# A fused four-layer conditional kernel: the fourth score chunk moved behind layer 1, the clip and add of layer 1 done in one go, GpSimd's weights held back

**Trace summary.** How to read it: one execution, slowest core, us unless ns; L and a number is a source line. 1 busy time by engine, 2 the same in 40 slices (tenths; PEclk the granted TensorE clock), 3 DMA queues, 4 the chain that set the end, 5 groups by cost and what they waited for, 6 DMA issues and landing times.

```text
span 365.2 us, 9346 instructions
## 1 busy us (share of the span) xinstructions
PE 292.1 (80%) x3981; PEld 225.8 (62%) x3981; DVE 245.2 (67%) x356; ACT 200.8 (55%) x278; POOL 146.4 (40%) x133
## 2 busy tenths in 40 slices
PE   4769966496869986998789988989899697868565
PEld 3536854282756875587648765877588466755343
DVE  0234696942798689758975899599958975693030
ACT  2404166623474696459545975596559636672122
POOL 8220314528442195218530773185318721460030
PEclk9858675658998998699869988987899887698899
DMA  6989877987754779467945796679477937000601
GB/s 200 361 198 209 194 193 166 225 136 170 171 146 117 144 213 206 120 121 202 228 125 89 201 222 172 125 207 225 127 133 181 197 116 146 18 2 10 138 13 57
DMA packets 61983, 56.80 MB, mean 156 GB/s; under 512 B 26760, under 2 KB 47160, under 8 KB 61814
## 3 DMA queue, kind: packets, MB, share of 16 engines
q1 hardware_dynamic: 61686, 55.99, 65.3%
q0 software_dynamic: 256, 0.22, 0.2%
HBM read 17.79 MB, written 8.92 MB: 73 GB/s over the span
## 4 chain that ended last, share of the span: by engine, by line
PE 34%; DVE 25%; issue 16%; POOL 11%; SPq 5%; ACT 5%; DMA 3%; ACTq 0%; POOLq 0%; DVEq 0%
POOL rest L474 6%; DVE row_max L739 5%; SPq L289 5%; PE psum L1015 5%; DVE x L788 4%; PE psum L1045 4%; DVE row_sum L749 4%; PE psum L999 4%; PE psum L1095 4%; DVE z L742 4%; PE psum L1065 4%; PE psum L1070 3%; ACT z L583 3%; DVE y L786 3%; POOL z L467 2%
## 5 line engine op out<-in xcount | busy, mean ns | idle before, releaser
L594 ACT ACTIVATE diag<-z_t 32x512 f32<-32x512 f32 x128 | 98.1, 766 | 29.4 <-DVE z_t L759 25.8
L467 POOL TENSOR_TENSOR z<-z,row_inv 128x512 f32<-128x512 f32 x32 | 34.3, 1074 | 145.3 <-DVE row_inv L752 134.6
L999 PE MATMUL psum<-gram 98*32 98x32 bf16 x2048 | 59.7, 307 | 5.1 <-DVE z L742 3.1
L999 PEld LDWEIGHTS psum<-gram 98*32 98x32 bf16 x2048 | 57.3, 218 | 10.4 <-issue 6.8
L1015 PE MATMUL psum<-diag,keys_v 128*16 128x128 f32 x1024 | 40.0, 310 | 13.7 <-ACT diag L594 13.7
L583 ACT ACTIVATE z<-z 128x512 f32<-128x512 f32 x32 | 24.7, 772 | 37.7 <-DVE z L742 37.1
L1015 PEld LDWEIGHTS psum<-diag,keys_v 128*16 128x16 f32 x1024 | 29.1, 116 | 26.1 <-ACT diag L594 14.6
L1055 PE MATMUL psum<-x,w_mod 128*128 128x256 f32 x128 | 39.5, 476 | 5.4 <-DVE x L779 5.4
L771 DVE COPY o_rows<-psum 128x512 f32<-128x512 f32 x32 | 33.2, 1037 | 11.7 <-PE psum L1015 11.7
L759 DVE STREAM_TRANSPOSE z_t<-z 128x512 f32<-128x512 f32 x32 | 35.4, 1107 | 8.4 <-POOL z L467 8.4
L1055 PEld LDWEIGHTS psum<-x,w_mod 128*128 128x128 f32 x128 | 30.4, 243 | 12.7 <-DVE x L779 6.6
(11 more groups left out here) (112 smaller groups left out, 374.0 us busy)
## 6 DMA issues: line engine op xcount, KB each, us to landing
gram<-part_h SPq DMA_DIRECT2D x48, 256.0 KB, 5.4
gram<-part_m SPq DMA_DIRECT2D x32, 256.0 KB, 6.6
x_in<-in_x_dram SPq DMA_DIRECT2D x8, 512.0 KB, 10.3
gram<-part_l SPq DMA_DIRECT2D x16, 256.0 KB, 3.7
keys_dram<-keys SPq DMA_DIRECT2D x32, 128.0 KB, 6.1
keys_v<-keys_dram SPq DMA_DIRECT2D x8, 512.0 KB, 4.4
o_t<-o_rows SPq DMA_DIRECT2D x32, 128.0 KB, 4.4
out_dram<-out_sb SPq DMA_DIRECT2D x8, 512.0 KB, 9.2
```

What stands on the lines that cost most here:

```text
L467: pool.tensor_tensor(z[:, b], z[:, b], row_inv[:, b, :].unsqueeze(2).to_broadcast([P, GC, 32]), ALU.mult).then_inc(norm_done, 1)
L594: act.activation(diag[r, b, :, r], z_t[r, b], ACT.Copy).then_inc(diag_done, 1)
L999: last = mm(psum[32 * q:32 * q + 32, SC + n % 2, 32 * g:32 * g + 32], left[:, :, q * G + grp], right[:, :, q * G + grp], start=True, stop= ...
```

**Starting point.**

| what | before |
|---|---|
| median of three runs | 370.59 us (367.45 to 371.05) |
| the profiled execution | 367.26 us, span 365.2 us, granted clock 0.839 |
| TensorE matmul busy | 292.1 us, 80% |
| VectorE / ScalarE / GpSimd busy | 245.2 / 200.8 / 146.4 us |
| chain that ended last: TensorE, VectorE, issue, GpSimd | 34, 25, 16, 11% |
| one middle step (from one first row maximum, 158.89, to the next, 196.43) | 37.54 us |
| means of softmax operations: row maximum, exponential, row sum, inverse product, transpose | 0.670, 0.772, 0.715, 1.074, 1.107 us |
| the additions that give x2 (L788), merged in the chain that ended last | at 107.83, 144.35, 181.90, 218.29, 254.68 and 290.06 us, 2.3 us each |

**Computes.**

```python
x = x + L0(x)   # kx = modulated_linear(x); softmax attention among the 16 heads of 16 channels, at each position; modulated_linear
x = x + L1(x)   # modulated linear, demodulated, plus bias, clipped to +-256
x = x + L2(x)   # down to 64 channels, relu, up, plus its input
x = x + L3(x)   # weight = U @ V of rank 30, plus bias

# the attention of L0: q = k = v = kx, (batch, n, head, channel)
scores = jnp.einsum('bnhd,bnjd->bnhj', q, k) / math.sqrt(D)
A = jax.nn.softmax(scores, axis=-1)
out = jnp.einsum('bnhj,bnjd->bnhd', A, v).reshape(B, N, F)
```

**Change tried.** TensorE computes the scores of chunk 3 after layer 1 instead of ahead of it. VectorE takes `shift` and `row_sums` of chunk 3 behind both halves of `add_l1`, which now stand next to each other. ScalarE evacuates the second half of layer 1 ahead of the exponential of chunk 3. GpSimd waits for x2 of the preceding pair before it makes the modulated weights of the output projection and of layer 1 (`modulate`, two products of 128 x 1024). The last step keeps its order but for GpSimd's wait.

```diff
@@ gpsimd body
                 if "B" in stages:
                     if s.i == 0:
                         pool.wait_ge(su_tab, 7)
+                    wait(pool, x2_done, 2 * s.i)
                     wait(pool, c1_mm, 2 * s.i)
                     modulate(1, s, 0, wo_done)
                     wait(pool, c2_mm, 2 * s.i)
@@ scalar body
                 if ends:
                     spread_diagonal(s, 2)
+                if "C" in stages:
+                    evacuate_l1(c, 1)
                 if "B" in stages and not ends:
                     exponent(s, 3)
-                if "C" in stages:
-                    evacuate_l1(c, 1)
@@ vector body
                 if "B" in stages:
                     shift(s, 2)
+                if ends:
                     shift(s, 3)
+                if "B" in stages:
                     row_sums(s, 2)
...
                 if "C" in stages:
                     add_l1(c, 0)
-                if "B" in stages and not ends:
-                    row_sums(s, 3)
-                    transpose(s, 2)
-                if "C" in stages:
                     add_l1(c, 1)
                 if "B" in stages and not ends:
+                    shift(s, 3)
+                    transpose(s, 2)
+                    row_sums(s, 3)
                     o_evacuate(s, 0)
                     transpose(s, 3)
@@ tensor body
                 if attention and not ends:
                     scores(s, 2)
-                    scores(s, 3)
                 if ends:
                     values(s, 0)
                     values(s, 1)
                 if rest:
                     layer1(c)
                 if attention and not ends:
+                    scores(s, 3)
                     values(s, 0)
                     values(s, 1)
```

**Forecast.** The prediction took TensorE's 3.66 us standstill for x2, late on VectorE, as the bound. About 2 us a step net over six steps gives about 12 us: 358.5 us, between 352 and 367 us 8 times in 10.

**Outcome.** The kernel now needs 3.2% less time.

| what | before | after |
|---|---|---|
| median of four runs (lowest to highest) | 369.25 us (367.45 to 371.05) | 355.27 us (353.27 to 356.29) |
| ratio, 95% interval | 1 | 0.968 (0.961 to 0.975) |
| profiled execution, span, granted clock | 367.26, 365.2 us, 0.839 | 356.29, 354.6 us, 0.884 |
| TensorE matmul / VectorE / ScalarE / GpSimd busy, us | 292.1 / 245.2 / 200.8 / 146.4 | 276.4 / 234.9 / 199.8 / 144.3 |
| mean of five middle steps (first row maximum to first row maximum) | (303.56 - 121.35) / 5 = 36.44 us | (293.19 - 118.45) / 5 = 34.95 us |

The 370.59 us that the prediction started from is the median of the first three runs of the kernel before.

A forecast was written before the change was run, and what follows sets the result against it.

The forecast's parts named there:

- The change takes that work out from between the halves: On VectorE, chunk 3's sums and chunk 2's transpose no longer stand between the two halves of x2.
- near 180: Time in the profiled step when x2 would be ready, instead of 184.2, with the second evacuation ending about 178.7.
- TensorE then is not waiting for x2 any more: TensorE ahead of the down-projection: other work lasts to 182.5, so the down-projection starts there, 1.7 us earlier.
- With no long idle time ahead of it may get the full clock: Down-projection on TensorE: without the 3.66 us standstill it may run at full clock, giving nearly 2 us more.
- About 2 us of idle time before layer 1 ... some tenths: TensorE before layer 1: about 2 us idle time added; layer 1, already at clock 0.68, costs only some tenths more.
- Chunk 3 becomes the new chain: From 179.6, chunk 3's shift through diagonals takes some 8 us; diagonals ready near 187.4 instead of 189.2.
- the loss that was feared from them: Stretched low key part split and slower layer 1 delay next scores 0.7 us a step: 375 us; slower chance 0.06.
- 2 us a step net: Gain left in each step after the added costs; over six steps about 12 us.
- some: Unsized part of the gain eaten by VectorE's low key part and GpSimd's weights beside chunk 3's tail.

**Why the prediction was right.**

| kernel | median, us | x2 ready, us into a step | granted clock of a step | steps of five with layer 1 in 3.72 us | steps of five with the down-projection's first matmuls in 1.08 us | mean step, us |
|---|---|---|---|---|---|---|
| before | 369.25 | 24.1 to 25.3 | 0.86 to 0.90 | 0 | 1 | 36.44 |
| the whole change | 355.27 | 19.9 to 21.5 | 0.91 to 1.00 | 5 | 5 | 34.95 |
| the change without GpSimd's wait | 359.07 | 19.9 to 21.6 | 0.95 to 1.00 | 5 | 5 | 34.89 |
| the change, chunk 3's scores ahead of layer 1 | 358.6 | 20.8 to 21.5 | 0.86 to 0.95 | 1 | 5 | 35.32 |
| before, with GpSimd's wait alone | 353.09 | 23.1 to 24.2 | 0.90 to 0.95 | 3 | 3 | 34.66 |
| before, with chunk 3's scores moved alone | 381.33 | 26.1 to 28.0 | 0.83 to 0.91 | 3 | 0 | 38.78 |
| before, the idle time filled with 11 unused matmuls | 362.94 | 24.3 to 25.3 | 0.95 to 1.00 | 3 | 5 | 35.26 |

(All but the medians are from the profiled execution of each kernel, over its five middle steps. x2 ready: the end of the last addition less the step's first row maximum. Each median was compared with its own runs of the kernel before, whose medians are 368.98 to 370.96 us.)

**The main cause.** x2, the output of layer 1 that the down-projection waits for, came too late. TensorE stood still for 2.2 to 3.7 us in each middle step, and in four of the five it went on at its lower clock (1.98 us for the down-projection's first matmuls, 1.08 at the full clock). The change gives x2 on the mean 4.0 us sooner, and the step took 34.95 us instead of 36.44. Every kernel that has x2 sooner gained, and the one that has it later lost (381.3 us). The clock alone can give most of it: with the wait filled by unused matmuls and x2 as late as before, the step took 35.26 us, 1.2 us less, and the kernel 362.9 us.

Two things had made x2 late: VectorE's last addition ran beside GpSimd's big weights and took 2.27 us instead of 0.69, and VectorE did other work between the two halves of x2. With nothing but GpSimd's wait added to the kernel before, the addition takes 0.69 us, and the time is 353.1 us, at least as good as the whole change. With the reordering alone, 359.1 us, the addition takes 0.69 us as well, since the weights then come after x2 by themselves: the reordering takes both away. No run took away the work between the halves alone. The two don't add up.

The chain of work that ended last shows a further part. In one middle step (from 158.89 us before, from 155.85 after) it is 2.55 us shorter up to the last addition, 1.5 us of it because GpSimd's subtraction for the keys takes 3.61 us beside one chunk of scores instead of 5.11 beside two; behind that point it is as long as before (14.42 and 14.53 us). With chunk 3's scores ahead of layer 1 again, and the subtraction slow again, the mean step is 35.32 us instead of 34.95, so this part isn't what most of the gain hangs on.

**"The change takes that work out from between the halves", x2 "near 180" (21.1 us into the step).** Right in size: 21.2. But the prediction had the reordering carry the gain and named the weights only as what stretches the addition. Holding back the weights was enough by itself, with x2 at 23.1 to 24.2 us.

**"TensorE then is not waiting for x2 any more", the down-projection 1.7 us earlier.** Wrong in detail: it starts 4.1 us earlier in the same step, 4.0 on the mean of the five, and still waits for x2 (0.87 us), since layer 1 ended 3.1 us sooner than was counted.

**"With no long idle time ahead of it may get the full clock", worth nearly 2 us.** Right: the first matmuls of the down-projection took 1.08 us instead of 1.98 and those behind them 1.03 instead of 1.92.

**"About 2 us of idle time before layer 1 ... some tenths" slower.** This step failed, in sign. The idle time was 1.21 us, 0.26 more than before, and layer 1 took 3.72 us instead of 5.41. The idle time right ahead doesn't decide it: layer 1 had run at 0.68 after 0.95 us of it. Nor does the wait for x2 decide it by itself. With x2 early but chunk 3's scores ahead of layer 1 again, layer 1 was slow in four of five steps (5.2 to 5.4 us); with these scores alone moved behind it, it took 3.72 us in three of five although TensorE waited 5.9 us and more for x2 in each. So the place of the scores has a large part in it; why it acts on the clock is not shown. Layer 1 also began 1.45 us earlier in the step, which the prediction did not see: beside one chunk of scores instead of two, GpSimd's subtraction took 3.60 us instead of 5.10 and VectorE's addition of layer 0 came sooner.

**"Chunk 3 becomes the new chain" (the chunk whose scores were moved), its diagonals ready near 187.4 (28.5 us into the step).** Right: 28.7, and the chain that ended last goes through chunk 3's softmax. (The terms given add up to 7.6 us and 187.2.) The waits that remain are the ones forecast, for the diagonals and behind the low key part, which took 2.27 us beside the weights; only the loss that was feared from them, a step longer than before, did not come.

**"2 us a step net".** A little high: the six steps gave 9.4 us in the profiled pair, 1.6 a step, of 10.6 us between the spans. The sum was near the mark partly by luck: the down-projection came 4.0 us sooner where 1.7 was counted, and on the mean of the five steps 2.5 us of it was lost again behind, where the prediction had put "some". By the medians the kernel went from 369.25 to 355.27 us, by 14.0; 12 were forecast, from 370.59 to 358.5 us.

What stays open: why GpSimd's wait alone does so well. x2 came only 1.1 us sooner on the mean, and TensorE still waited 3.1 to 3.9 us for it in four of five steps; behind waits of 3.56 and 3.42 us its first matmuls took 1.08 us, behind one of 3.10 us 1.97. The length of the wait alone doesn't tell where the clock falls. Open too is whether the reordering adds anything once the weights wait. The whole change and the wait alone aren't told apart (ratios to the kernel before of 0.961 to 0.975 and of 0.947 to 0.972). On the same chip the wait alone took 348.3 to 355.3 us and the reordering alone 357.1 to 359.4; their middle steps are as long (34.66 and 34.89 us), and where the rest of that difference comes from was not followed up.

The Trainium skill, "SBUF — State Buffer", section "Who interferes with whom", has the rule behind the slow addition: a VectorE instruction with two SBUF inputs contends with a GpSimd instruction that reads SBUF. The trace agrees: 2.27 us beside the weights, 0.69 us without.

**What to carry to other kernels.**

Before moving work to get a late result sooner, look at what runs beside its last operation: here one wait on GpSimd, which held back work needed only a step later, did at least as much as that wait and a reordering of three engines together. An idle time of TensorE is to be counted with the matmuls that may run at the lower clock behind it: filling it with useless work gave 1.2 us a step. Moving one engine's work alone, while another engine still takes the results in the old order, can turn the gain round: 381 us with the scores moved later on TensorE and VectorE's order kept.

**What the runs showed of the hardware.**

While scores run, work of other engines on SBUF is held up. In the timeline of the changed kernel:

```profile
171.15 2.06 ACT L584 ACTIVATE z<-z 128x512 f32<-128x512 f32 x1 [1.25 <-DVE z L743]
...
171.41 1.93 PE L1001 MATMUL psum<-gram 98*32 98x32 bf16 x61
...
178.36 0.63 ACT L584 ACTIVATE z<-z 128x512 f32<-128x512 f32 x1 [3.60 <-DVE z L743]
```

The exponential that meets the scores takes 2.06 us, the next one 0.63. GpSimd's subtraction of 128x1024 elements (L474) takes 5.10 us beside two chunks of scores, 3.60 beside one, 2.13 beside none. With the operands of the scores read from adjacent elements instead of 512 bytes apart, no operation of the two kinds is held up any more, the scores take 183 ns each instead of 308 (21.7 us of TensorE in all instead of 61.3), and the kernel, whose scores are then of other elements than the reference's, takes 330.1 us, 25 us below the changed kernel, where the change itself gained 14. A layout of the keys that allows such reads was not tried. What in the memory does it is not shown, nor what part it has that four matmuls in turn then read the same elements.

The Trainium skill, "Advanced Engine Details and Errata", section "SBUF Cachelines", says that reads that each fall on another line of 16 bytes are penalised; the 308 and 183 ns agree. "SBUF — State Buffer" of the Trainium skill says in "Who interferes with whom" that ScalarE never waits on another engine's accesses; here its exponential took three times as long beside TensorE's scattered reads, so the measurement decides against that.
